# A 32-sequence attention with a routed gate, one core: another order in the step, another passage between its stages, constant products at the start, a shared ending

## The chip, the cores and the metric
The kernel runs on one core of a Trainium2 chip. The metric is the device time of one execution in microseconds (us), lower is better. The core's engines run side by side, each through its own queue in program order, and meet at semaphores: PE (TensorE, matmuls; PEld is its weight load), DVE (VectorE), ACT (ScalarE), POOL (GpSimd) and SP, whose queue issues the DMAs here. "Granted clock" is the share of its full 2.4 GHz that TensorE was given in a stretch: 1.0, or 0.5, which is 1.2 GHz.

## What is computed
For x of shape [32, 256, 128] (B sequences, T tokens, D features) and xn = layernorm(x), cut to what matters:

```python
q = (xn @ wq).reshape(B, T, 2, 4, 128)               # 2 groups of 4 heads
k = einsum(xn @ wk_down, wk_up); v = einsum(xn @ wv_down, wv_up)   # 32 latent columns per group
scores = einsum(q, k) * 128**-0.5                    # causal, 256 x 256 for each of 8 heads
s = (softmax(scores) @ v).reshape(B, T, 1024) @ wo
sel = argmax(gelu(xn[:, -1] @ Wp1 + bp1) @ Wp2 + bp2)             # one of 8 experts per sequence
h = gelu(xn @ W1[sel] + b1[sel]); r = h @ W2[sel] + b2[sel]
g = silu(xn + 0.3 * (r @ Wo + bo))
out = x + s * g
```

## The kernel before
Weights are first folded together on PE (W2 with Wo, wq with wk_up, wv_up with wo), while a small chain picks each sequence's expert. What follows are two stages, each written as steps `s` in which every engine works on several sequences at once, each at another phase. The step functions are `step1(s, ...)` and `step2(s, ...)`, one of each per engine. `run` unrolls the first steps (up to `FIRST1` or `FIRST2`), loops over four steps a turn (`CYC` buffers), and unrolls the last ones. `join` interleaves stage one's last `LEFT` steps with stage two's first `BEGUN`.

**Stage one** (steps 0 to 37): layernorm, transposed sequence xT (L913), h (L923), v (L933), the expert's output (L945); the gate of all 32 sequences and xT, split into two f16 parts, stay in SBUF. DVE, POOL and PE also scale the query and key weights by a chain counted in `kq_dve` (`key_units_on_queries`, `query_units`, `unit_roots`, `scaled_queries`), tied to steps 3 to 5.

**Stage two** (steps 0 to 40), for sequence b:
- step b: PE forms `queries` and `keys` (L1038 to L1040, f16 in three products); ACT copies the leading part (q_hi L600, k L616), DVE subtracts for the rest (q_lo L852, k L858). SP stacks them into `q_stack` and `k_stack` for the score matmuls, the queries of two sequences at a time, eight DMAs behind each other (L353, L355).
- step b+3: six units of `scores` (L1096, L1098), each followed by a maximum on DVE (L830). Unit u reuses the bank of unit u-2, so it waits for that maximum.
- step b+4: PE turns the maxima (L1108), ACT writes them as `m_row` (L588), two DMAs put them into `q_stack` (L337). With them PE forms the scores again, transposed and shifted, in six tiles t (`shifted`, L1123, L1124, L1127); ACT takes the exponent (L569); for t = 2 and 5 POOL cuts what lies above the diagonal (L467).
- each tile is rounded to f16 by ACT (`leading`, L578, into p_hi), and the remainder p_lo = probs - p_hi is taken by DVE for t = 0 and 3 (L823) and by POOL for t = 1, 2, 4 and 5 (L478). Tiles 0 to 2 belong to group 0, 3 to 5 to group 1. For the last two sequences DVE takes all six.
- step b+5: `weighted` products with v (L1147 to L1149) for group 0 and, at the step's end, group 1. The first of a pair of heads waits for its tile's remainder: in group 1 for tiles 3, 4 and 5 in turn.
- later: division on DVE (L840, L844), transposition (L1071), copy (yT, L624), projection (L1079), times the gate on DVE (L883, `sg_ok`), plus x on POOL (L490, `res_ok`), and a store of two sequences (L397).

In a step b stands for "s minus the lag", so in one step POOL handles the remainders of s-5, the sum with x of s-7 and a cut of s-4. Two lines name the order in which ACT rounds the tiles, by which POOL and DVE wait:

```python
ROUNDED = (1, 2, 0, 3, 4, 5)
def rounded(b, t):
    return PU * b + ROUNDED.index(t) + 1
```

Names in the trace: `big` holds probs, p_hi and p_lo; `zth` is the buffer of the sum; `xb` that of the gated product.

## Time and profile before
| | before |
|---|---|
| median of 3 executions | 422.92 us (422.07, 422.92, 423.17) |
| the profiled execution | 421.77 us |
| its span, first to last instruction | 419.9 us |
| PE / PEld busy | 382.7 us (91%) / 320.4 us (76%) |
| DVE busy | 336.6 us (80%) |
| ACT busy | 321.5 us (77%) |
| POOL busy | 272.9 us (65%) |

The span divides into the folding of the weights (PE's first instruction starts at 8.43 us), stage one from about 28 us, the passage to stage two from about 107 to 131 us, stage two's regular steps up to about 393 us, and the ending. In a row of the trace the time from one instruction's start to the next one's start says how long the engine needs for it; the printed length of a matmul is longer, since matmuls overlap. A bracket at a row's end gives the idle time before it and who ended it.

### The profile page before, as it was taken

What the parts mean: (1) busy time and instruction counts of PE and PEld (TensorE: products, weight loads), DVE (VectorE), ACT (ScalarE), POOL (GpSimd) and SP (SyncE); (2) the same over time, 40 slices, a digit from 0 to 9 for tenths busy, and PEclk for the clock granted to TensorE, in tenths of its full rate; (3) what the DMA queues carried; (4) which work ended last, traced back from release to release, by engine and by line L of the source; (5) the groups of instructions that cost most, each with busy time, mean ns of one, the idle gap of its engine ahead of it and who ended that gap; (6) DMA issues with size and microseconds to landing.
All of it is one profiled execution on the core that took longest, in us unless ns stands there. A gap on an engine that the chain in (4) does not pass through costs nothing.

```text
span 419.9 us, 15123 instructions
## 1 busy us (share of the span) xinstructions
PE 382.7 (91%) x4772; PEld 320.4 (76%) x4772; DVE 336.6 (80%) x860; ACT 321.5 (77%) x718; POOL 272.9 (65%) x364
## 2 busy tenths in 40 slices
PE   0989999999878999999999999999999999999764
PEld 0868999999745678887888877888878888876553
DVE  3558999998576888888788887888878888788761
ACT  1345778877618899898988989989899898988760
POOL 4215777676103878778877788877887778887521
PEclk9988999999979999999999999999999999999985
DMA  8433555565133333234242343323434234342110
GB/s 249 126 121 131 169 189 184 175 195 183 38 90 77 98 82 92 84 89 112 76 121 82 85 111 95 99 82 85 110 87 108 82 84 115 83 116 76 46 33 25
DMA packets 50953, 45.02 MB, mean 107 GB/s; under 512 B 5939, under 2 KB 40548, under 8 KB 50916
## 3 DMA queue, kind: packets, MB, share of 16 engines
q1 hardware_dynamic: 47650, 42.39, 36.0%
q10 hardware_dynamic: 3266, 2.16, 1.8%
q8 instruction: 20, 0.33, 0.3%
q14 instruction: 17, 0.14, 0.1%
HBM read 11.80 MB, written 4.19 MB: 38 GB/s over the span
## 4 chain that ended last, share of the span: by engine, by line
PE 61%; POOL 17%; issue 6%; ACT 5%; DVE 4%; DMA 2%; SPq 2%; POOLq 1%; ACTq 0%; DVEq 0%
POOL big L478 16%; PE bank L1096 8%; PE bank L945 7%; PE bank L923 6%; PE bank L1079 5%; PE bank L1098 5%; PE bank L1147 4%; PE bank L1123 4%; PE bank L1149 3%; PE bank L1148 3%; PE bank L933 3%; ACT big L569 2%; PE bank L1124 2%; PE bank L913 2%; PE bank L1127 2%
## 5 line engine op out<-in xcount | busy, mean ns | idle before, releaser
L478 POOL TENSOR_TENSOR big<-big 128x512 f16<-128x512 f32 x120 | 150.4, 1266 | 4.2 <-ACT big L578 1.6
L830 DVE TENSOR_REDUCE neg_max<-bank 128x2 f32<-128x512 f32 (+1 forms) x192 | 130.6, 684 | 24.5 <-PE bank L1098 23.2
L569 ACT ACTIVATE big<-bank 128x512 f32<-128x512 f32 x192 | 112.2, 594 | 24.7 <-PE bank L1124 24.2
L578 ACT CAST big<-big 128x512 f16<-128x512 f32 x192 | 114.1, 614 | 0.0
L1147 PE MATMUL bank<-v_w,big 128*128 128x33 f16 x768 | 68.4, 178 | 11.0 <-POOL big L478 6.0
L1147 PEld LDWEIGHTS bank<-v_w,big 128*128 128x128 f16 x768 | 61.2, 96 | 22.2 <-POOL big L478 8.7
L1096 PE MATMUL bank<-k_stack,q_stack 96*128 96x128 f16 (+1 forms) x512 | 73.8, 249 | 4.2 <-DMA q_stack<-q_lo 2.4
L467 POOL TENSOR_SCALAR_AFFINE_SELECT big<-big 128x512 f32<-128x512 f32 x64 | 40.7, 637 | 47.5 <-ACT big L569 47.5
L1149 PE MATMUL bank<-v_w,big 128*128 128x33 f16 x768 | 67.9, 177 | 0.0
L1148 PE MATMUL bank<-v_w,big 128*128 128x32 f16 x768 | 67.9, 177 | 0.0
L1148 PEld LDWEIGHTS bank<-v_w,big 128*128 128x128 f16 x768 | 60.2, 96 | 0.9
L1098 PE MATMUL bank<-causal,identb 128*128 128x256 bf16 (+1 forms) x192 | 60.4, 315 | 0.0
L1149 PEld LDWEIGHTS bank<-v_w,big 128*128 128x128 f16 x768 | 60.0, 96 | 0.0
L823 DVE TENSOR_TENSOR big<-big 128x512 f16<-128x512 f32 x72 | 57.3, 804 | 1.8 <-ACT big L578 1.8
L490 POOL TENSOR_TENSOR zth<-xb,x_in 128x256 f32<-128x256 f32 x32 | 24.1, 754 | 42.0 <-DVE xb L883 41.0
L1123 PE MATMUL bank<-q_stack,k_stack 97*128 97x512 f16 x128 | 48.5, 379 | 1.3 <-ACT big L569 1.0
L1096 PEld LDWEIGHTS bank<-k_stack,q_stack 96*128 96x128 f16 x512 | 38.4, 98 | 14.1 <-DVE neg_max L830 4.7
L1079 PEld LDWEIGHTS bank<-U,xT 128*128 128x128 f32 x256 | 35.0, 200 | 2.7 <-ACT xT L624 1.5
L1079 PE MATMUL bank<-U,xT 128*128 128x128 f32 x256 | 35.9, 285 | 0.7 <-ACT xT L624 0.7
L945 PE MATMUL bank<-big 128*128 128x128 f32 x256 | 35.7, 282 | 0.0
L540 ACT ACTIVATE big<-bank,big 128x256 f32<-128x256 f32 x64 | 26.8, 470 | 11.3 <-PE bank L923 11.3
L923 PE MATMUL bank<-xT,big 128*128 128x256 f32 x128 | 35.1, 399 | 0.1
(167 smaller groups left out, 785.6 us busy)
## 6 DMA issues: line engine op xcount, KB each, us to landing
big<-big SPq DMA_DIRECT2D x32, 321.0 KB, 2.7
q_stack<-q_hi SPq DMA_DIRECT2D x64, 128.0 KB, 2.5
x_in<-L_attn_x SPq DMA_DIRECT2D x32, 128.0 KB, 2.3
q_stack<-q_lo SPq DMA_DIRECT2D x64, 64.0 KB, 2.2
x_in<-L_attn_x SPq DMA_DIRECT2D x16, 256.0 KB, 3.1
out<-zth SPq DMA_DIRECT2D x16, 256.0 KB, 3.1
v_w<-v_all SPq DMA_DIRECT2D x16, 132.0 KB, 2.1
k_stack<-k_parts SPq DMA_DIRECT2D x30, 64.0 KB, 2.1
```

Source lines behind the costliest of these rows:

```text
L478: nc.gpsimd.tensor_tensor(p_lo[:, b % 2, t, :], probs[:, t, :], p_hi[:, b % 2, t, :], ALU.subtract).then_inc(lo_rest, 1)
L569: nc.scalar.activation(probs[:, t, :], bank[4 + t % 2][:, :], ACT.Exp).then_inc(exp_ok, 1)
L578: nc.scalar.copy(p_hi[:, b % 2, t, :], probs[:, t, :]).then_inc(p_hi_ok, 1)
L830: nc.vector.tensor_reduce(neg_max[:, b % 2, blk, R * g + heads.start:R * g + heads.stop], bank[2 + u % 2][:, :].rearrange("p (h k) -> p h ...
L945: last = mm(bank[4 + b % 2][:, D * j:D * j + D], hT[:, b % 2, f, 128 * j:128 * j + 128], wsel[:, b % CYC, W2O_AT + D * f:W2O_AT + D * f + ...
L1079: last = mm(bank[7][:, D * j:D * j + D], yT[:, g, 128 * j:128 * j + 128], U[:, g, :], start=(g == 0), stop=(g == G - 1))
L1096: mm(at[:, width * i:width * i + width], q_stack[0:KR, r, c, g, 128 * blk:128 * blk + 128], k_stack[0:KR, g, kc, 0:width], start=(i == 0), ...
L1098: mm(at[:, :].rearrange("p (h k) -> p h k", k=width)[:, :, 128 * blk:128 * blk + 128], identb[:, :], causal[:, 0:n, :], start=False, stop= ...
L1123: mm(at[:, :], keys, q_stack[0:KM, 2 * part:2 * part + 2, c, g, :], start=True, stop=False)
L1147: mm(at, hi, v_lead, start=(n == 0), stop=False)
L1148: mm(at[:, 0:L], hi, v_rest, start=False, stop=False)
L1149: last = mm(at, lo, v_lead, start=False, stop=(n == len(pieces) - 1))
```

## The change
All of it is order, waits and a few added instructions; the products computed are the same.
1. **Start.** `occupied(n)` issues n matmuls of constants (128x512, bf16, into bank 5, which nobody reads): 11 before PE waits for the first small weights, 2 and 1 in the next two waits.
2. **Weights' units.** The chain of `kq_dve` is tied to steps 5 to 7 instead of 3 to 5 (`KQ_READ`), and DVE does its `step1(3)` ahead of it.
3. **Passage.** Queries 0 and 1 and keys 0, 1 and 2 are formed in stage one's steps 9 to 12, now unrolled (`FIRST1` is 14); queries 2 and 3 and key 3 (`OPENED` is 4) between its last steps (`opened`). Stage two's step 3 begins with the scores. DVE's last gates and v remainders move behind queries 2 and 3, two gates and v_kept's last into step 3. ACT takes one exponent of a single element (`warm`) between the stages.
4. **Step of stage two.** On ACT: the maxima's row first, both exponents next, then `leading` 0 and 4, the queries, `leading` 3 and 5. On POOL: the remainders of tiles 4 and 5 stand ahead of the sum with x.
5. **Ending.** For the last two sequences DVE takes tiles 1, 0, 4 and 3, POOL 2 and 5. The last sequence's maxima are turned inside step 34 (unit 6) instead of at step 35's start, its sum with x is DVE's, and the last two sequences are stored one by one.

```diff
-        def join(step1, step2):
+        def join(step1, opened):
             for k in range(LEFT):
                 step1(B + LAGS1 - LEFT + k, 0, 0, False)
-                if k < BEGUN:
-                    step2(k, 0, 0, False)
+                if k < 2:
+                    opened(k)
...
         LEFT, BEGUN = 5, 3
-        LAGS1, FIRST1 = 6, 10
+        LAGS1, FIRST1 = 6, 14
         LAGS2, FIRST2 = 9, 10
...
-        KQ_READ = {4: 8, 6: 12}
+        KQ_READ = {6: 8, 8: 12}
+        Q_EARLY, K_EARLY = {9: (0,), 11: (1,)}, {10: (0, 1), 12: (2,)}
+        OPENED = 4
...
+        ENDING = B - 2
+
+        def at_end(b, looped):
+            return not looped and b >= ENDING
...
+        END_LEAD, END_REST = (1, 0, 4, 3), (2, 5)
...
+        ROUNDED = (1, 2, 0, 4, 3, 5)
...
+                    if not looped and b == B - 2:
+                        sp.wait_ge(res_ok, B - 1)
+                        sp.dma_start(out_v[b:b + 1, :, :, :].rearrange("e p j d -> p e j d"), res[:, c:c + 1, :, :]).then_inc(out_last[0], 16)
+                        sp.wait_ge(res_last, 1)
+                        sp.dma_start(out_v[b + 1:b + 2, :, :, :].rearrange("e p j d -> p e j d"), res[:, c + 1:c + 2, :, :]).then_inc(out_last[1], 16)
...
+                    if at_end(b, looped) and t not in END_REST:
...
+                if live(s - 5, looped):
+                    remainder(s - 5, PU - 2)
+                    remainder(s - 5, PU - 1)
                 b = s - 7
-                if live(b, looped):
+                if live(b, looped) and (looped or b < B - 1):
...
-                if live(s - 5, looped):
-                    remainder(s - 5, PU - 2)
-                    remainder(s - 5, PU - 1)
...
+                if not looped:
+                    for b in Q_EARLY.get(s, ()):
+                        query_lead(b, 0, 0)
+                    for b in K_EARLY.get(s, ()):
+                        key_lead(b, 0, 0, False)
...
+            def opened(k):
+                query_lead(2 + k, 0, 0)
+                if k == 1:
+                    key_lead(3, 0, 0, False)
...
-                if live(s - 5, looped):
-                    exponent(s - 5, PU - 2)
-                b = s - 4
-                if live(b, looped):
+                def row_of_maxima(b):
                     act.wait_ge(mT_ps, b + o + 1)
                     if b >= 1:
                         for done in m_stacked[(b - 1) % 2]:
                             act.wait_ge(done, 16 * (uses(b - 1, w, 2) + 1))
                     nc.scalar.mul(m_row[:, :], bank[0][0:H, 0:T], 1.0 / M_UNIT).then_inc(m_row_ok, 1)
+
+                if live(s - 4, looped) and (looped or s - 4 < B - 1):
+                    row_of_maxima(s - 4)
                 if live(s - 5, looped):
+                    exponent(s - 5, 4)
+                    exponent(s - 5, 5)
                     leading(s - 5, 0)
-                    exponent(s - 5, 5)
+                    leading(s - 5, 4)
+                b = s
+                if live(b, looped) and b >= OPENED:
+                    query_lead(b, o, w)
+                if live(s - 5, looped):
                     leading(s - 5, 3)
...
-                    leading(s - 5, 4)
                     leading(s - 5, 5)
...
+                if not looped and s == B + 2:
+                    row_of_maxima(B - 1)
+
+            join(step1, opened)
+            act.wait_ge(dve_const, 1)
+            nc.scalar.activation(warm[:, :], ones_row[:, 0:1], ACT.Exp).then_inc(warm_ok, 1)
             run(act, step2, LAGS2, FIRST2, begun=BEGUN)
...
+                        key_rest(3, 0, False)
+                    if not looped and s == BEGUN and u == 5:
+                        value_rest(B - 1, 0)
+                        gated(B - 2, 0)
+                        gated(B - 1, 0)
+                    if u == 0 and live(s - 5, looped) and at_end(s - 5, looped):
+                        for t in (1, 0):
+                            remainder(s - 5, t)
...
+                        units = {2: (), 4: (4, 3)}[u] if at_end(s - 5, looped) else {2: (0,), 4: (3,)}[u]
...
+                        if not looped and b == B - 1:
...
+                            nc.vector.tensor_tensor(res[:, b % CYC, :, :], sg[:, b % 2, :, :], x_in[:, b % CYC, :, :], ALU.add).then_inc(res_last, 1)
+
+            step1(B + 1, 0, 0, False)
+            query_rest(2, 0, 0)
+            summed(B - 3, 0)
+            gated(B - 4, 0)
+            value_rest(B - 2, 0)
+            summed(B - 2, 0)
+            gated(B - 3, 0)
+            query_rest(3, 0, 0)
+            summed(B - 1, 0)
...
+            def opened(k):
+                pe.wait_ge(xT_lo_ok, B - 1)
+                pe.wait_ge(q_lo_ok, 2 + k)
+                queries(2 + k, 0)
+                if k == 1:
+                    pe.wait_ge(xT_lo_ok, B)
+                    pe.wait_ge(k_lo_ok, 3)
+                    keys(3, 0, False)
...
+                if not looped:
+                    for b in Q_EARLY.get(s, ()):
+                        pe.wait_ge(xT_lo_ok, s - 2)
+                        pe.wait_ge(parts_step, 2)
+                        queries(b, 0)
+                    for b in K_EARLY.get(s, ()):
+                        pe.wait_ge(xT_lo_ok, s - 2)
+                        keys(b, 0, False)
...
+                    if not looped and s - 1 in Q_EARLY:
+                        pe.wait_ge(q_lo_ok, Q_EARLY[s - 1][-1] + 1)
+                    if not looped and s - 1 in K_EARLY:
+                        pe.wait_ge(k_lo_ok, K_EARLY[s - 1][-1] + 1)
...
+            def occupied(n):
+                for _ in range(n):
+                    mm(bank[5][:, :], identb[:, :], causal[:, :, :].rearrange("p r k -> p (r k)"), start=True, stop=True)
+
             pe.wait_ge(pool_const, 2)
+            occupied(11)
...
+            occupied(2)
             pe.wait_ge(last_step, 5)
             tr(bank[6][:, 32:32 + B], xnlast, ident[0:B, 0:B]).then_inc(last_T, 1)
+            occupied(1)
...
-                    if u == 0 and live(s - 4, looped):
+                    if u == 0 and live(s - 4, looped) and (looped or s - 4 < B - 1):
                         maxima_by_head(s - 4)
+                    if u == 6 and not looped and s == B + 2:
+                        maxima_by_head(B - 1)
...
+                    if u == 2 and live(s, looped) and s >= OPENED:
+                        pe.wait_ge(m_row_ok, s + o - 3)
+                        queries(s, o)
...
+            join(step1, opened)
             run(pe, step2, LAGS2, FIRST2, begun=BEGUN)
```

ACT in one step of stage two, before (q_hi are the queries, m_row the maxima, `big<-bank` an exponent, `big<-big` a rounded tile):

```order
L569 ACTIVATE big<-bank4 128x512
L588 ACTIVATE m_row<-bank0 8x256
L578 CAST big<-big 128x512
L569 ACTIVATE big<-bank5 128x512
L578 CAST big<-big 128x512
L600 CAST q_hi<-bank0 128x512
L578 CAST big<-big 128x512 x2
L569 ACTIVATE big<-bank4 128x512
```

And the same place in the changed kernel:

```order
L631 ACTIVATE m_row<-bank0 8x256
L615 ACTIVATE big<-bank4 128x512
L615 ACTIVATE big<-bank5 128x512
L624 CAST big<-big 128x512 x2
L549 CAST q_hi<-bank0 128x512
L624 CAST big<-big 128x512 x2
L615 ACTIVATE big<-bank4 128x512
```

Two rounded tiles (0 and 4) now stand ahead of the queries where tiles 0 and 3 stood, and the maxima's row stands ahead of both exponents.

POOL in such a step, before (`zth<-xb,x_in` is the sum with x, AFFINE_SELECT a cut):

```order
L478 TENSOR_TENSOR big<-big 128x512 x2
L467 AFFINE_SELECT big<-big 128x512
L490 TENSOR_TENSOR zth<-xb,x_in 128x256
L478 TENSOR_TENSOR big<-big 128x512 x2
L467 AFFINE_SELECT big<-big 128x512
```

And now:

```order
L499 TENSOR_TENSOR big<-big 128x512 x2
L488 AFFINE_SELECT big<-big 128x512
L499 TENSOR_TENSOR big<-big 128x512 x2
L514 TENSOR_TENSOR zth<-xb,x_in 128x256
L488 AFFINE_SELECT big<-big 128x512
```

The sum moved behind the second pair of remainders (tiles 4 and 5).

PE's first rows, before:

```order
L952 MATMUL bank7<-ident,x_store 128x32
L953 MATMUL bank7<-ident,x_store 128x32
L954 MATMUL bank7<-ident,x_store 128x8
L956 MATMUL bank7<-ident,x_store 128x8 x2
L959 MATMUL bank6<-ident,x_store 128x32
L961 MATMUL bank6<-x_store 128x32
```

And now:

```order
L1059 MATMUL bank5<-causal,identb 128x512 x11
L1064 MATMUL bank7<-ident,x_store 128x32
L1065 MATMUL bank7<-ident,x_store 128x32
L1066 MATMUL bank7<-ident,x_store 128x8
L1068 MATMUL bank7<-ident,x_store 128x8 x2
L1059 MATMUL bank5<-causal,identb 128x512 x2
L1072 MATMUL bank6<-ident,x_store 128x32
L1059 MATMUL bank5<-causal,identb 128x512
L1075 MATMUL bank6<-x_store 128x32
```

Three groups of constant products were put between and ahead of the transposes.

## Rows read from the trace of the kernel before
**Rows 1.** Page, part 2: granted clock in 40 slices of 10.5 us, in tenths
```profile
PEclk9988999999979999999999999999999999999985
```
**Rows 2.** Waits of PE: waiting line, who ended it; us in total, times, longest
```profile
PE bank L1147 <- POOL big L478: 6.0, 27, 0.3
PE bank L1147 <- DVE big L823: 5.0, 8, 1.3
```
**Rows 3.** Chain that ended last: start us, us, what; projections four steps apart
```profile
211.23 0.89 PE bank L1079 x8
...
246.33 0.89 PE bank L1079 x8
```
**Rows 4.** Timeline of PE, one step: start us, length us, then the instruction
```profile
249.15 0.18 PE L1147 MATMUL bank<-v_w,big 128*128 128x33 f16 x1
...
252.42 0.18 PE L1149 MATMUL bank<-v_w,big 128*128 128x33 f16 x1
252.86 0.19 PE L1147 MATMUL bank<-v_w,big 128*128 128x33 f16 x1 [0.27 <-POOL big L478]
```
**Rows 5.** Timeline of ACT, the same step
```profile
247.35 0.60 ACT L578 CAST big<-big 128x512 f16<-128x512 f32 x1
248.25 0.58 ACT L600 CAST q_hi<-bank 128x512 f16<-128x512 f32 x1 [0.29 <-PE bank L1040]
248.73 1.14 ACT L578 CAST big<-big 128x512 f16<-128x512 f32 x2
```
**Rows 6.** Timeline of POOL, the same step, then step 32
```profile
249.39 0.73 POOL L490 TENSOR_TENSOR zth<-xb,x_in 128x256 f32<-128x256 f32 x1 [1.18 <-DVE xb L883]
250.08 2.73 POOL L478 TENSOR_TENSOR big<-big 128x512 f16<-128x512 f32 x2
...
372.32 2.72 POOL L478 TENSOR_TENSOR big<-big 128x512 f16<-128x512 f32 x2
```
**Rows 7.** Timeline of DVE: two maxima in the passage; a remainder in that step, in step 32
```profile
117.99 1.27 DVE L830 TENSOR_REDUCE neg_max<-bank 128x2 f32<-128x512 f32 x2
...
248.20 0.68 DVE L823 TENSOR_TENSOR big<-big 128x512 f16<-128x512 f32 x1
...
372.67 1.37 DVE L823 TENSOR_TENSOR big<-big 128x512 f16<-128x512 f32 x1
```
**Rows 8.** Timeline of PE, passage between the stages
```profile
107.79 0.27 PE L1038 MATMUL bank<-x_store,A_parts 128*128 128x256 f16 x1
...
108.45 0.27 PE L1038 MATMUL bank<-x_store,wkd_parts 128*128 128x256 f16 x1
...
111.96 1.06 PE L945 MATMUL bank<-big 128*128 128x128 f32 x8
...
133.59 0.38 PE L1096 MATMUL bank<-k_stack,q_stack 96*128 96x256 f16 x2
```
**Rows 9.** Timeline of SP's queue in the passage
```profile
124.83 0.72 SPq L337 DMA_DIRECT2D q_stack<-m_row  x1
...
130.80 0.59 SPq L355 DMA_DIRECT2D q_stack<-q_lo  x1
```
**Rows 10.** Chain that ended last, the passage: a transfer, start and length in us
```profile
117.67 2.13 DMA q_stack<-q_lo
```
**Rows 11.** Windows, stage one: busy us of PE, PEld, DVE, ACT, POOL; clock, DMA
```profile
60.00:70.00 10.00, 10.00 (x77) 9.59 (x77) 9.72 (x42) 8.05 (x25) 7.12 (x17) 1.00 0.58 186
```
**Rows 12.** Timeline of PE, start: transposes of 128x128 twice
```profile
11.40 3.38 PE L968 MATMUL bank<-ident,x_store 128*128 128x128 f32 x16
...
23.32 1.04 PE L1015 MATMUL bank<-ident,x_store 128*128 128x128 f32 x8
```
**Rows 13.** Timeline of POOL, ending: a sum with x beside DVE, the last sum
```profile
397.85 1.10 POOL L490 TENSOR_TENSOR zth<-xb,x_in 128x256 f32<-128x256 f32 x1 [1.57 <-DVE xb L883]
...
416.40 0.72 POOL L490 TENSOR_TENSOR zth<-xb,x_in 128x256 f32<-128x256 f32 x1 [3.72 <-DVE xb L883]
```
**Rows 14.** Timeline of DVE, ending: three remainders of the last but one sequence
```profile
397.68 2.41 DVE L823 TENSOR_TENSOR big<-big 128x512 f16<-128x512 f32 x3
```

More of the change, by code:

```diff
@@ L455, in _ @@
                 step1(s, 0, 0, False)
-                if s == 4:
+                if s == 6:
                     pool.wait_ge(kq_dve, 9)
@@ L925, in step1 @@
                     last.then_inc(h_ps, 1)
-                    if not looped and s in (3, 5):
+                    if not looped and s in (5, 7):
                         units(s)
@@ L1152, in step2 @@
                 ending = not looped and s >= B + 3
-                first = not looped and s == BEGUN
-                if first:
-                    queries(s)
-                    keys(s)
                 for u in range(8):
```

228 lines of the change are left out of this document (113 added, 115 removed).

## The prediction
> **What bounds the kernel now.** I read the page's clock first. TensorE is granted its full clock nearly everywhere; the exceptions are slices 3 and 4 (21 to 42 us), slice 12 (115 to 126 us) and the last two [rows 1]. Next, which engine is full: PE is busy 91% of the span, more than any other. Then the chain that ended last, for the length of a regular step of stage two: projections four steps apart start at 211.23 and 246.33, so a step is 35.10 / 4 = 8.78 us [rows 3]. The waits of PE say what in such a step is not work: the weighted products (L1147) wait for POOL's remainder 27 times, 6.0 us in all, and in eight other places for DVE's, 5.0 us [rows 2]. The reader is to see that the first wait comes once in nearly every regular step, so it is a price per step.
>
> The timeline of one step shows its size. The last product ahead of the wait starts at 252.42 and the next at 252.86, where such products otherwise follow each other within 0.03: 0.41 us are lost. The row prints 0.27 of idle time [rows 4], so 0.14 lies beside it. The mean printed wait is 6.0 / 27 = 0.22, and with the 0.14 it is **0.36 us per step**. The cause is on POOL: its two remainders start at 250.08 and end at 252.81, and ahead of them stands the sum with x, which idled 1.18 us for DVE's product with the gate and took until 250.08 [rows 6]. PE goes on at 252.86, right behind POOL's end.
>
> **The regular steps.** The change swaps these two on POOL and lets ACT round tile 4 ahead of the queries. On ACT five operations (two exponents, the maxima's row, two rounded tiles) stand ahead of q_hi before and after; the second rounding now belongs to tile 4 and ends at 247.95 at the earliest, or up to 0.29 later, by what ACT idles ahead of q_hi, since the row of maxima has to wait for PE first [rows 5]. So POOL can start remainder 4 near 248.3. Tile 5 is rounded where the pair behind the queries ended, 248.73 + 1.14 = 249.87 [rows 5]. POOL needs 2.73 for two remainders, 1.37 each while DVE works beside it [rows 6], so remainder 5 ends near 249.87 + 1.37 = 251.2, and the sum with x (0.73) by 252.0. PE wants tile 5 at 252.45. The margin is 1.2 us, and the wait should go: 27 x 0.36 = **9.7 us**. Bounds: 26 times 0.33 are 8.6, 27 times 0.41 are 11.1. What is next late is PE itself, whose packed step is 8.78 - 0.36 = about 8.4 us. The sum comes to stand behind both remainders, some 1.9 us later than before; only a store waits for it, and it covers this by a step. POOL's cut of tile 2, behind all of them, starts where it did or earlier.
>
> On POOL's swap a rule of the Trainium skill speaks, for which I first give the rows. Alone, DVE's remainder takes 0.68 (at 248.20). At 372.67, 0.35 after POOL started a pair, it takes 1.37 [rows 6, 7], so DVE waits out POOL's operation. In the ending the order is the other way: DVE starts at 397.68, POOL's sum 0.17 later takes 1.10 instead of 0.72 and DVE's first is not stretched much (2.41 for three) [rows 13, 14]. The engine that starts first holds the other off. The changed step puts POOL's remainder 4 near 248.3, and DVE's tile 0 starts at 248.20. The Trainium skill, page *SBUF — State Buffer*, section *Who interferes with whom*, states that a DVE instruction with two SBUF inputs contends with a GpSimd instruction that reads SBUF, and that whoever issues first gets the shared pair for the whole instruction. By that rule, the rows agree; with DVE first the swap costs nothing, with POOL first it is rival B.
>
> **The start.** `occupied` issues its eleven products from POOL's first constants on, while PE is idle until 8.43 us; they end ahead of the small weights, so they delay nothing. What they may give is the clock after them. The sixteen 128x128 transposes at 11.40 take 3.38 us, 0.21 each; eight of the same form at 23.32 take 1.04, 0.13 each [rows 12]. If all sixteen run at the faster pitch, 16 x 0.08 = **1.3 us**. Bounds: 0 (the weights behind them are awaited anyway) to 2.5. The low clock in slices 3 and 4 I take to stay: nothing there is filled by the change. The weights' units, moved from steps 3 to 5 to steps 5 to 7, are the same work in the same queues: 0, bounds -0.7 to +0.7.
>
> **The passage.** Queries and keys cost PE 0.66 and 0.33 us a sequence [rows 8]. Moved into steps 9 to 12, two queries and three keys are 2 x 0.66 + 3 x 0.33 = 2.3 us, and they lie on the path: stage one has PE busy 10.00 of 10 us and DVE 9.72 [rows 11]. I add 2.5. In the join two sequences (2 x 0.99) go and queries 2, queries 3 and keys 3 (1.65) come, 0.33 less. So the last product of stage one (L945), at 111.96 before [rows 8], starts at 111.96 - 0.33 + 2.5 = 114.1, and the scores about 1.0 later, at 115.1, with no wait for stacked queries. DVE follows by 0.7 us and makes six maxima at 0.64 each [rows 7], to about 119.6, and a turn on PE and a copy on ACT later the maxima's DMA can issue, near 120.5. Before it issued at 124.83 [rows 9]: 4.3 us earlier. Why this DMA: the queue issues eight DMAs of queries behind it, the last at 130.80 [rows 9]; with the 2.13 that such a transfer takes [rows 10] it lands at 132.93, and PE reads the queries at 133.59 [rows 8], only 0.66 later. So PE gains between 4.3 and 4.3 + 0.66. I take **4.5 us**, bounds 2.5 (if the half clock of slice 12, which I expect to go with the idle time ahead of it, comes again) and 6.
>
> **The ending.** PE now turns the last maxima inside step 34 and waits there for DVE, which may have a stretched remainder (1.37) and a maximum (0.64) in hand [rows 7]: about +1.1. Against it, PE waits 5.0 us in eight places for DVE's remainders [rows 2]; DVE's six at 0.80 (2.41 / 3) [rows 14] become four, 1.6 us less per sequence, and the maxima's row no longer stands at step 35's start: I count 1.9 of the 5.0. The last sum with x takes POOL 0.72 [rows 13]; on DVE, without the change of engine, some 0.35 less; half the last store, 0.2. Together 1.1 - 1.9 - 0.35 - 0.2 = **-1.3 us**, bounds +0.5 and -4.5.
>
> **Sum.** 9.7 + 1.3 + 4.5 + 1.3 = 16.8 us. The profiled execution took 421.77 us (span 419.9), so one like it would take 405.0. It lay below the three others; their mean with it is 422.48, and 422.48 - 16.8 = **405.7 us**, which I predict for the median.
>
> **Rivals.**
> *A, the forecast.* 405.7, own range 402 to 409.
> *B, POOL gets in first (slower).* Place: DVE's remainder 0 at 248.20, the one that PE reads first, at 249.15 [rows 4, 7]. If remainder 4 starts on POOL ahead of it, DVE waits for POOL's whole operation, which in the rows makes 1.37 of 0.68 with a head start of 0.35, and more with a smaller one: about 0.95 longer. The product at 249.15 has 0.27 to spare (248.88 to 249.15), so PE loses 0.7 a step in place of 0.36: 27 x 0.34 = 9 us slower than before in the steps, and with the other terms (-7.1) about 424.5. It decides from the point where tile 4 is rounded more than some 0.15 us ahead of DVE's start. For it: the earliest end of the rounding, 247.95. Against it: the maxima's row first, which takes most of the 0.29, and a step that settles with DVE ahead.
> *C, half the wait comes back.* ACT is close to full, and a queries or keys copy that comes later, or a DVE remainder stretched by POOL, gives PE a new wait of half the old one: 16.8 - 4.9, so 410.6. For it: before, four parties met within 0.4 us here. Against: the margin of 1.2 us worked out above.
> *D, the low clock goes too.* In slices 3 and 4 and the last two the granted clock is 0.8, 0.8, 0.8 and 0.5 [rows 1]; if the fuller PE keeps it up, 3 us at the start and 2 at the end come on top: 401.
> *E, the passage gives nothing*, since the scores start earlier but PE then waits for the first exponents: 410.2, which C's time covers.
>
> **How the numbers follow.** Chances: A 0.56, B 0.13, C with E 0.16, D 0.15. The range has to leave out at most 2 in 10; B lies apart on the other side and is left out. From D's far end to C's: **399.5 to 412.5**. A measurement of this kernel can tell about 0.3% (1.3 us) from no change; A, C and D lie far beyond it and B just at it, so faster 0.85, within 0.3% 0.05, slower 0.10.
>
> **What the profile after would show.** Right: a regular step of 8.40 us between projections; no group of PE waits for POOL's remainder some 27 times; POOL's sum behind the second pair. Passage: first scores near 115, the maxima's DMA near 120.5, no half clock in slice 12. Start: sixteen transposes in about 2.1 us. Ending: PE waiting about 1 us for a maximum in step 34. Wrong: DVE's remainders at 1.3 us or more in each regular step with PE waiting for them (B), a step of 8.6 with another wait on ACT's or DVE's copies (C), fewer slices below full clock (D).

## The result and the profile after
| | before | changed |
|---|---|---|
| median of 4 executions | 422.5 us (421.77 to 423.17) | 408.18 us (407.16 to 409.71) |
| the profiled execution | 421.77 us | 407.25 us |
| its span | 419.9 us | 405.5 us |
| PE / PEld busy | 382.7 (91%) / 320.4 us (76%) | 376.2 (93%) / 316.4 us (78%) |
| DVE busy | 336.6 us (80%) | 333.8 us (82%) |
| ACT busy | 321.5 us (77%) | 318.7 us (79%) |
| POOL busy | 272.9 us (65%) | 286.9 us (71%) |

The ratio changed to before is 0.9664, 95% interval 0.9622 to 0.9706: some 14.3 us faster. The forecast was 405.7 us, with a range of 399.5 to 412.5. Medians here are of all executions, while ratios and intervals leave out those in the slower of the chip's two states, so a ratio can differ a little from the quotient of two medians.

The granted clock in 40 slices, now of 10.1 us (page, part 2), against [rows 1]:

```profile
PEclk9889999999999999999999999999999999999988
```

Slice 12, which held 0.7 before, is full. The low clock of slices 3 and 4 has moved to slices 2 and 3, and the last two slices show 0.8 and 0.8.

PE's waits in the changed kernel, to be read against [rows 2] (waiting line, who ended it; us, times, longest):

```profile
PE bank L1233 <- DVE xn L913: 5.0, 2, 2.6
...
PE bank L1233 <- DVE big L892: 2.3, 3, 1.4
...
PE bank L978 <- DVE x_store L749: 1.7, 1, 1.7
...
PE bank L1209 <- DMA q_stack<-m_row: 1.5, 1, 1.5
...
PE bank L1194 <- DVE neg_max L899: 1.3, 1, 1.3
```

The wait for POOL's remainder, 27 times before, is gone. What came instead stands, but for one wait, outside the regular steps: two waits for a division (L913) in the ending, one in stage one (L978, the first early queries). The three for DVE's remainders lie at 130.82, 165.21 and 395.98; the one at 165.21 is looked at below.

The chain that ended last gives the regular step, as [rows 3] did:

```profile
187.57 0.89 PE bank L1165 x8
...
195.87 0.90 PE bank L1165 x8
...
229.39 0.89 PE bank L1165 x8
```

Most neighbours lie 8.30 apart (187.57 to 195.87), those across a turn of the loop a little more; from 195.87 to 229.39 four steps take 33.52, 8.38 each, against 8.78.

One step of POOL, DVE and ACT, beside [rows 5 to 7]. POOL:

```profile
240.12 2.69 POOL L499 TENSOR_TENSOR big<-big 128x512 f16<-128x512 f32 x2 [0.40 <-ACT big L624]
242.77 1.18 POOL L514 TENSOR_TENSOR zth<-xb,x_in 128x256 f32<-128x256 f32 x1
```

DVE, the two remainders of the step:

```profile
239.86 0.68 DVE L892 TENSOR_TENSOR big<-big 128x512 f16<-128x512 f32 x1
...
242.58 0.78 DVE L892 TENSOR_TENSOR big<-big 128x512 f16<-128x512 f32 x1
```

DVE starts tile 0 at 239.86, POOL tile 4 at 240.12: DVE is ahead by 0.26 us and takes 0.68. POOL's pair ends at 242.81, just as DVE starts tile 3, so DVE is held for 0.1 only; POOL's sum then takes 1.18 where it took 0.73, and nobody waits for it.

Not every step goes so. Between projections 2 and 3 POOL came first at tile 4 and DVE's tile 0 took twice its time:

```profile
163.36 1.15 POOL L499 TENSOR_TENSOR big<-big 128x512 f16<-128x512 f32 x1 [0.40 <-ACT big L624]
```

```profile
163.65 1.41 DVE L892 TENSOR_TENSOR big<-big 128x512 f16<-128x512 f32 x1
```

PE waits 0.44 us for it at 165.21, and this step takes 9.55 us where a step without it takes 8.30.

Where the time went, from the profiled executions. A mark is the start of a product that both have: the first and the twelfth group of the expert's output (L945, now L1052), and the projections, numbered by sequence.

| from one mark to the next | before, us | after, us | gained | forecast |
|---|---|---|---|---|
| start to first expert output | 34.33 | 31.58 | +2.75 | +1.3 |
| to the twelfth | 28.31 | 32.44 | -4.13 | -2.5 |
| to projection 0 | 87.06 | 80.34 | +6.72 | +7.0 |
| to projection 3 | 26.26 | 26.18 | +0.08 | +1.1 |
| to projection 27 | 209.85 | 200.83 | +9.02 | +8.3 |
| to the end of the span | 34.13 | 34.12 | +0.01 | +1.7 |
| sum | 419.94 | 405.49 | +14.45 | +16.8 |

The forecast's 27 waits of 0.36 us are put where they lie in the trace of before: three ahead of projection 3, 23 between projections 3 and 27, one behind (the sum is that of the unrounded terms). The +7.0 are its 4.5 for the passage and the 2.5 that it spent ahead of the twelfth output.

The rows for the marks, of the changed kernel:

```profile
31.58 0.66 PE L1052 MATMUL bank<-big 128*128 128x128 f32 x4
...
64.02 0.66 PE L1052 MATMUL bank<-big 128*128 128x128 f32 x4
...
144.36 0.50 PE L1165 MATMUL bank<-U,xT 128*128 128x128 f32 x3
...
170.54 0.94 PE L1165 MATMUL bank<-U,xT 128*128 128x128 f32 x7
...
371.37 0.50 PE L1165 MATMUL bank<-U,xT 128*128 128x128 f32 x3
...
400.98 1.16 PE L1165 MATMUL bank<-U,xT 128*128 128x128 f32 x8 [0.67 <-ACT xT L662]
```

and of the kernel before:

```profile
34.33 0.93 PE L945 MATMUL bank<-big 128*128 128x128 f32 x4
...
62.64 0.55 PE L945 MATMUL bank<-big 128*128 128x128 f32 x3
...
149.70 0.39 PE L1079 MATMUL bank<-U,xT 128*128 128x128 f32 x2
...
175.96 0.27 PE L1079 MATMUL bank<-U,xT 128*128 128x128 f32 x1
...
385.81 0.38 PE L1079 MATMUL bank<-U,xT 128*128 128x128 f32 x2
...
413.79 2.07 PE L1079 MATMUL bank<-U,xT 128*128 128x128 f32 x8 [0.68 <-ACT xT L624]
```

### The profile page after: what moved, and what is told of

It is laid out like the page before. It is cut to its first block, busy times and chain, and to the rows that moved or that the text cites. A ratio compares the mean times of both kernels' runs of the same rounds, so it can differ in the third digit from the quotient of the medians.

```text
span 405.5 us, 15079 instructions
## 1 busy us (share of the span) xinstructions
PE 376.2 (93%) x4786; PEld 316.4 (78%) x4786; DVE 333.8 (82%) x857; ACT 318.7 (79%) x719; POOL 286.9 (71%) x367
## 4 chain that ended last, share of the span: by engine, by line
PE 74%; DVE 8%; ACT 5%; issue 4%; SPq 3%; DMA 3%; POOL 2%; ACTq 0%; DVEq 0%; POOLq 0%
PE bank L1182 9%; PE bank L1052 6%; PE bank L1165 6%; PE bank L1209 6%; PE bank L1030 6%; PE bank L1184 5%; PE bank L1233 4%; PE bank L1235 4%; PE bank L1234 4%; PE bank L1157 3%; PE bank L1210 3%; PE bank L1213 3%; PE bank L1040 3%; ACT big L624 2%; PE bank L978 2%
## 5 line engine op out<-in xcount | busy, mean ns | idle before, releaser
L899 DVE TENSOR_REDUCE neg_max<-bank 128x2 f32<-128x512 f32 (+1 forms) x192 | 130.4, 683 | 13.7 <-PE bank L1184 12.1
L615 ACT ACTIVATE big<-bank 128x512 f32<-128x512 f32 x192 | 108.0, 587 | 27.6 <-PE bank L1210 21.8
L624 ACT CAST big<-big 128x512 f16<-128x512 f32 x192 | 111.4, 615 | 0.0
L1182 PE MATMUL bank<-k_stack,q_stack 96*128 96x128 f16 (+1 forms) x512 | 72.4, 245 | 5.5 <-DVE neg_max L899 2.9
L1233 PEld LDWEIGHTS bank<-v_w,big 128*128 128x128 f16 x768 | 60.7, 96 | 15.9 <-issue 7.3
L1233 PE MATMUL bank<-v_w,big 128*128 128x33 f16 x768 | 64.7, 178 | 7.3 <-DVE xn L913 5.0
L1235 PE MATMUL bank<-v_w,big 128*128 128x33 f16 x768 | 64.6, 178 | 0.0
L1234 PE MATMUL bank<-v_w,big 128*128 128x32 f16 x768 | 64.6, 178 | 0.0
L892 DVE TENSOR_TENSOR big<-big 128x512 f16<-128x512 f32 x68 | 55.1, 813 | 8.3 <-ACT big L624 6.3
L1234 PEld LDWEIGHTS bank<-v_w,big 128*128 128x128 f16 x768 | 59.4, 96 | 0.9
L1235 PEld LDWEIGHTS bank<-v_w,big 128*128 128x128 f16 x768 | 59.3, 96 | 0.0
L514 POOL TENSOR_TENSOR zth<-xb,x_in 128x256 f32<-128x256 f32 x31 | 35.5, 1146 | 4.2 <-DVE xb L943 4.2
L1052 PE MATMUL bank<-big 128*128 128x128 f32 x256 | 35.5, 281 | 0.0
L1210 PE MATMUL bank<-causal_t,identb 128*128 128x256 bf16 x128 | 35.2, 275 | 0.0
L1030 PE MATMUL bank<-xT,big 128*128 128x256 f32 x128 | 32.9, 380 | 0.0
```

Source lines behind the costliest of these rows:

```text
L615: nc.scalar.activation(probs[:, t, :], bank[4 + t % 2][:, :], ACT.Exp).then_inc(exp_ok, 1)
L624: nc.scalar.copy(p_hi[:, b % 2, t, :], probs[:, t, :]).then_inc(p_hi_ok, 1)
L899: nc.vector.tensor_reduce(neg_max[:, b % 2, blk, R * g + heads.start:R * g + heads.stop], bank[2 + u % 2][:, :].rearrange("p (h k) -> p h ...
L1052: last = mm(bank[4 + b % 2][:, D * j:D * j + D], hT[:, b % 2, f, 128 * j:128 * j + 128], wsel[:, b % CYC, W2O_AT + D * f:W2O_AT + D * f + ...
L1182: mm(at[:, width * i:width * i + width], q_stack[0:KR, r, c, g, 128 * blk:128 * blk + 128], k_stack[0:KR, g, kc, 0:width], start=(i == 0), ...
L1233: mm(at, hi, v_lead, start=(n == 0), stop=False)
```

## The experiments
Two questions: what in the step makes the gain, and what in the start, the passage and the ending became of the rest. Executions of one kernel lie 2 to 5 us apart here, so small differences are read from the marks, each in one profiled execution, and the large ones from the ratio to the kernel before on the same chip. Experiments 1 to 4, 5 to 8 and 9 to 12 ran on three different chips, and the changed kernel did not run beside them: its ratio is compared with theirs only across chips.

**1. The step: POOL's order alone, on the kernel before.**

```diff
                 if live(s - 5, looped):
+                    remainder(s - 5, PU - 2)
+                    remainder(s - 5, PU - 1)
                 b = s - 7
...
-                if live(s - 5, looped):
-                    remainder(s - 5, PU - 2)
-                    remainder(s - 5, PU - 1)
```

> The kernel before with one edit: POOL takes the remainders of tiles 4 and 5 ahead of the sum with x; ACT's order stays. Theory 1 (what delays tile 5 is the sum, which waits for DVE's product with the gate): tile 4 is rounded near 249.3 and tile 5 near 249.9, so POOL's two remainders end near 252.1, still ahead of PE's 252.45, and nearly the whole wait goes: regular step 8.40 to 8.50 us, total some 7 to 10 us below the kernel before (ratio 0.977 to 0.984). Rival (ACT's order is what counts, tile 4 rounded too late): POOL only starts 0.3 to 0.8 us earlier, PE still waits about half: step 8.6, 4 to 5 us. Port rival: DVE's remainders get longer, step 8.8 or more, no gain.

Measured: 420.3 us, ratio 0.9894 (0.9851 to 0.9937). Projections 3 and 23 of this kernel:

```profile
175.05 0.72 PE L1079 MATMUL bank<-U,xT 128*128 128x128 f32 x5
...
347.44 0.83 PE L1079 MATMUL bank<-U,xT 128*128 128x128 f32 x6
```

The step is (347.44 - 175.05) / 20 = 8.62 us, where the kernel before has 8.76 between the same projections. PE's wait for POOL is gone, and yet only 0.15 of the 0.40 came. PE's weight load now waits for DVE once a step:

```profile
PEld bank L1147 <- DVE big L823: 13.3, 29, 0.7
```

DVE and POOL of this kernel show why:

```profile
249.06 1.39 DVE L823 TENSOR_TENSOR big<-big 128x512 f16<-128x512 f32 x1
```

```profile
247.62 2.28 POOL L478 TENSOR_TENSOR big<-big 128x512 f16<-128x512 f32 x2 [1.28 <-PE bank L1149]
```

POOL's second remainder starts about 248.75, 0.3 ahead of DVE's tile 3, and holds it: 1.39 us instead of 0.68, and PE's products wait for it in place of POOL's. Theory 1 of the expectation had the step at 8.40 to 8.50 and missed; the rival had the size (8.6) with the wrong reason, since PE no longer waits for POOL.

**2. The step: ACT's old order back, POOL's new one kept.**

```diff
+                if live(s - 5, looped):
+                    exponent(s - 5, 4)
                 if live(s - 4, looped) and (looped or s - 4 < B - 1):
                     row_of_maxima(s - 4)
                 if live(s - 5, looped):
-                    exponent(s - 5, 4)
-                    exponent(s - 5, 5)
                     leading(s - 5, 0)
-                    leading(s - 5, 4)
+                    exponent(s - 5, 5)
+                    leading(s - 5, 3)
...
-                    leading(s - 5, 3)
+                    leading(s - 5, 4)
                     leading(s - 5, 5)
```

> The changed kernel with ACT's old order back (exponent, row of maxima, tile 0, exponent, tile 3, queries, tiles 4 and 5); POOL keeps its new order. Theory 1: the step stays at 8.38 to 8.45 us, the total within 1.5 us of the changed kernel (407 to 410). Rival (ACT's order carries a good part): step 8.5 to 8.6, 411 to 414 us.

Measured: 412.33 us, ratio 0.9707 (0.9637 to 0.9777).

```profile
170.03 0.72 PE L1166 MATMUL bank<-U,xT 128*128 128x128 f32 x5
...
342.95 0.72 PE L1166 MATMUL bank<-U,xT 128*128 128x128 f32 x5
```

8.65 us a step, with the pattern of experiment 1: DVE's tile 3 takes 1.39 (at 244.56), and PE's weight loads wait for DVE's remainders once in nearly every step:

```profile
PEld bank L1234 <- DVE big L893: 12.7, 28, 1.5
```

The rival holds, with a step a little above its 8.5 to 8.6: ACT's order carries 0.27 us of the step (8.65 to 8.38) once POOL's order stands. The interval of the total still meets the changed kernel's, so it is the step that shows this.

**3. The step: POOL's old order back, ACT's new one kept.**

```diff
-                if live(s - 5, looped):
-                    remainder(s - 5, PU - 2)
-                    remainder(s - 5, PU - 1)
                 b = s - 7
...
+                if live(s - 5, looped):
+                    remainder(s - 5, PU - 2)
+                    remainder(s - 5, PU - 1)
```

> The changed kernel with POOL's sum with x back ahead of the remainders of tiles 4 and 5; ACT keeps its new order. Theory 1: the wait of PE for POOL's last remainder comes back, since the sum still waits for DVE's product with the gate: step 8.7 to 8.78 us, total 415 to 418 us. Rival (with tile 4 rounded early the sum's place is free): step 8.4, 408 us.

Measured: 416.55 us, ratio 0.9805 (0.9741 to 0.9868). PE's wait is back, in number and in size:

```profile
PE bank L1233 <- POOL big L499: 6.5, 28, 0.5
```

```profile
170.63 0.61 PE L1165 MATMUL bank<-U,xT 128*128 128x128 f32 x4
...
345.99 0.72 PE L1165 MATMUL bank<-U,xT 128*128 128x128 f32 x5
```

The step is 8.77, as in the kernel before (8.76). ACT's order alone is worth nothing; POOL's alone 0.15; the two together 0.40.

**4. The step: rival B's condition made.** ACT rounds tile 4 ahead of tile 0, so that POOL is first.

```diff
-                    leading(s - 5, 0)
                     leading(s - 5, 4)
+                    leading(s - 5, 0)
```

> The changed kernel, but ACT rounds tile 4 ahead of tile 0, so POOL starts its remainder some 0.5 us earlier and DVE finds the port taken. This measures the price of rival B of the prediction. If that price is as forecast, DVE's remainder of tile 0 takes 1.2 to 1.6 us instead of 0.68 and PE's first weighted product waits: step 8.7 to 9.1 us, total 415 to 425 us. If DVE's slack hides it: step 8.38 to 8.45, total 407 to 410 us, with the stretched remainder still seen in the trace.

Measured: 426.8 us, ratio 1.0064 (1.0034 to 1.0094): slower than the kernel before. PE's waits, then a remainder of tile 0 on DVE, of this kernel:

```profile
PE bank L1233 <- DVE big L892: 16.5, 31, 0.9
```

```profile
246.48 1.38 DVE L892 TENSOR_TENSOR big<-big 128x512 f16<-128x512 f32 x1
```

```profile
171.55 0.72 PE L1165 MATMUL bank<-U,xT 128*128 128x128 f32 x5
...
352.98 0.72 PE L1165 MATMUL bank<-U,xT 128*128 128x128 f32 x5
```

POOL's remainder stood at 246.16, DVE's at 246.48: 1.38 us instead of 0.68, and PE waits for it in 31 steps. The step is 9.07 us, inside the expected 8.7 to 9.1; the total is 2 us above the expected range. Half a microsecond in ACT's order turns 14 us of gain into a loss of about 3.

**5 to 7. The start.** The constant products taken out (5); the chain of units back at steps 3 to 5 (6); both (7).

```diff
-            occupied(11)
...
-            occupied(2)
...
-            occupied(1)
```

```diff
-        KQ_READ = {6: 8, 8: 12}
+        KQ_READ = {4: 8, 6: 12}
...
-            step1(3, 0, 0, False)
             key_units_on_queries()
...
-            for s in range(4, FIRST1):
-                if s == 7:
+            for s in range(3, FIRST1):
+                if s == 5:
                     unit_roots()
```

> The changed kernel without its fourteen constant products. In the changed kernel's trace the first product of stage one's expert output (L945 of before) starts at 31.58 us where it started at 34.33, the half clock of 28 to 35 us is gone and lies at 10 to 14 and 20 to 24 instead. Theory (the constant products brought this): the half clock comes back near 28 to 35 us, that product starts near 34 us, the total is 2 to 3 us above the changed kernel. Rival (it is the moved chain of units, whose work no longer stands in steps 3 to 5): the product starts at 31.5 to 32.5 without them too, the total is the same within 1 us.

> The changed kernel with the chain of the weights' units back at steps 3 to 5. In the changed kernel PE waits 1.70 us for DVE in step 9 (the first early queries), behind DVE's 2.4 us of scaling in step 7, and that turn takes 4.95 us instead of 2.42 + 0.66. Theory (the chain costs about the same wherever PE runs at full clock): the fifth such product 1.5 to 2.5 us later than in the changed kernel, the twelfth within 0.7 us of it (64.0 us). Rival (the late place is the dearer, since DVE is full there): the twelfth 1.5 to 2.5 us earlier, near 62 us, and the total by as much.

> Both undone: no constant products, the chain at steps 3 to 5; all else as changed. If the two parts are independent, the start is that of the kernel before (first product of the expert's output near 34.3 us, half clock at 28 to 35) and the twelfth comes near 62.6 us plus what early queries and keys cost before it (2.3 us), 64.9. The total says what the start and the chain together are worth: 0 to 2 us above the changed kernel.

| | median, us | ratio (interval) | first expert output | twelfth | between |
|---|---|---|---|---|---|
| changed | 408.18 | 0.9664 (0.9622 to 0.9706) | 31.58 | 64.02 | 32.44 |
| 5, no constants | 408.28 | 0.9690 (0.9650 to 0.9730) | 31.22 | 63.68 | 32.46 |
| 6, chain early | 407.55 | 0.9676 (0.9630 to 0.9722) | 31.77 | 62.77 | 31.00 |
| 7, both | 414.29 | 0.9797 (0.9671 to 0.9924) | 33.92 | 64.93 | 31.01 |

Without the constants the first output comes at 31.22, not at 34, so the theory of 5 fell: beside the late chain they are worth nothing that the runs can tell. Its rival, the moved chain, isn't shown either, since with the chain early the output comes at 31.77 (6). The timeline of the changed kernel shows both halves of their effect:

```profile
11.31 2.93 PE L1082 MATMUL bank<-ident,x_store 128*128 128x128 f32 x16
...
19.77 3.40 PE L1096 MATMUL bank<-x_store,gate_all 128*128 128x128 f32 x16
```

and that of the kernel without them:

```profile
11.33 3.62 PE L1079 MATMUL bank<-ident,x_store 128*128 128x128 f32 x16
...
20.76 2.05 PE L1093 MATMUL bank<-x_store,gate_all 128*128 128x128 f32 x16
```

The sixteen transposes gain 0.7 with the constants (3.62 to 2.93), and sixteen products at 20 us lose 1.35 (2.05 to 3.40), since the granted clock there is now low. Windows of the changed kernel (columns as in [rows 11]):

```profile
10.00:14.00 4.00, 3.92 (x21) 3.61 (x21) 1.81 (x12) 1.61 (x4) 1.18 (x6) 0.58 1.13 340
...
20.00:24.00 4.00, 3.74 (x19) 3.34 (x19) 0.57 (x1) 1.39 (x4) 0.00 (x0) 0.57 0.00 0
28.00:35.00 7.00, 6.92 (x61) 6.12 (x61) 5.87 (x26) 4.96 (x16) 4.06 (x10) 1.00 0.51 171
```

Neither size is fixed. In the nine profiled executions with constants the transposes take 1.91 us (experiments 6 and 10) to 3.56 (experiment 4), and the low clock at 20 us appears in two of the nine.

Between the marks the chain's late place costs 32.44 - 31.00 = 1.4 us. But the marks cut here in the wrong place. Late, PE waits 1.70 us for DVE behind the first mark (L978 above, behind 2.4 us of scaling); early, that wait is gone and PE waits about as long ahead of the mark, until 29.52 in 6:

```profile
PE bank L1019 <- DVE a_unit L786: 1.9, 1, 1.9
```

Up to the twelfth output the early chain is 1.25 us ahead with constants (62.77 for 64.02) and 1.25 behind without (64.93 for 63.68), and both 6 and 7 have a stretch of half clock behind 30 us that the others lack. So no cost of either place is shown, and the medians of 6 and of the changed kernel are 0.6 apart, which they can't tell.

In 7 both marks came as expected (33.92 and 64.93 for 34.3 and 64.9), but the total of 414.29 us lies 4 us above the expectation; its interval is wide and still meets the changed kernel's. Its profiled execution is 5.0 us longer than the changed kernel's: 0.9 of it lies ahead of the twelfth output, 0.3 between that and projection 0, and the rest behind. Three of its steps ahead of projection 5 take 9.45 to 9.56 us, each with a remainder of DVE stretched to 1.49 us or more, where the changed kernel has one such step. It also has the low clock from 118 to 125, although the passage is the changed one:

```profile
118.00:125.00 7.00, 6.54 (x32) 3.71 (x32) 4.95 (x11) 0.96 (x2) 0.00 (x0) 0.51 0.25 62
```

What puts the low clock there in 7 and not in 5, 6 or the changed kernel stays open. The kernel before and experiment 1, which share 7's start, have it there too.

**8. The passage and the ending alone:** experiments 2, 3 and 7 in one kernel, so that only these two parts of the change are left.

```diff
-        ROUNDED = (1, 2, 0, 4, 3, 5)
+        ROUNDED = (1, 2, 0, 3, 4, 5)
...
-            occupied(11)
...
-        KQ_READ = {6: 8, 8: 12}
+        KQ_READ = {4: 8, 6: 12}
```

> Only the passage and the ending of the change: no constant products, the chain at steps 3 to 5, ACT's and POOL's orders of stage two as before. The regular step is to be 8.76 us, as before. The passage: projection 0 at 149.7 before, with the 2.3 us that early queries and keys cost already in it; the prediction's 4.5 us would put it near 145.2. The ending as in the changed kernel. Total 416 to 419 us: 4 to 6 us below the kernel before. Rival (the passage gains only together with the new orders): within 2 us of the kernel before.

Measured: 417.52 us, ratio 0.9892 (0.9863 to 0.9921), some 4.6 us below the kernel before. The passage and the ending together gain without the new orders, and the rival falls. That it is the passage which gains is read from the marks of the other kernels: from the twelfth output to projection 0 it takes 87.6 us in experiment 1, which has the old passage, and 80.0 in experiment 3, which has the new one and the old step.

**9. The ending: the division ahead of tile 0's remainder.**

```diff
-                        for t in (1, 0):
-                            remainder(s - 5, t)
+                        remainder(s - 5, 1)
                     if u == 0 and live(s - 6, looped):
                         divide(s - 6)
+                    if u == 0 and live(s - 5, looped) and at_end(s - 5, looped):
+                        remainder(s - 5, 0)
```

> The changed kernel; in the last two sequences' steps DVE divides ahead of tile 0's remainder instead of behind it. In the changed kernel PE's first weighted product there waits 2.57 us (step 35) and as long again in step 36 for that division, which stands on DVE behind a remainder that itself waits 2.50 us for ACT's rounding. Theory (the division's place costs 0.75 us a step): from projection 27 to projection 31, 29.6 us in the changed kernel, comes to 28.1; total 1 to 1.5 us less. Rival (ACT's rounding is what PE then waits for): less than 0.3 us.

Measured: 405.19 us, ratio 0.9547 (0.9481 to 0.9614). From projection 27 to 31:

```profile
371.72 0.50 PE L1166 MATMUL bank<-U,xT 128*128 128x128 f32 x3
...
398.60 0.60 PE L1166 MATMUL bank<-U,xT 128*128 128x128 f32 x3 [0.68 <-ACT xT L662]
```

26.88 us, where the changed kernel needs 400.98 - 371.37 = 29.61: 2.7 us, more than the 1.5 expected. Part of it is the clock: the changed kernel's second stretch of half clock (395.7 to 399.1) has no counterpart here, and from projection 30 to 31 it takes 3.05 us for 3.97. Up to projection 30 the gain is 1.8. The two waits for the division are gone.

**10. The ending: the last maxima turned at step 35's start again.**

```diff
-                    if u == 0 and live(s - 4, looped) and (looped or s - 4 < B - 1):
+                    if u == 0 and live(s - 4, looped):
                         maxima_by_head(s - 4)
-                    if u == 6 and not looped and s == B + 2:
-                        maxima_by_head(B - 1)
```

> The changed kernel with the last sequence's maxima turned at step 35's start again. In the changed kernel PE waits 1.26 us (1.42 from start to start) inside step 34 for DVE's last maximum. Theory (the wait is a plain loss): it goes, step 35 gets the turn, the row and its transfer back, which the first shifted product of the last sequence does not need before them: 1.0 to 1.4 us less between projections 27 and 31. Rival (the early turn pays for itself: exponents of the last sequence start earlier): equal or up to 1.5 us more.

Measured: 406.19 us, ratio 0.9578 (0.9509 to 0.9647).

```profile
368.44 0.39 PE L1163 MATMUL bank<-U,xT 128*128 128x128 f32 x2
...
396.66 0.49 PE L1163 MATMUL bank<-U,xT 128*128 128x128 f32 x2 [0.67 <-ACT xT L662]
```

28.22 us between the projections, 1.4 less at the same mean clock (0.88), and PE's wait of 1.3 us for the last maximum is gone. The theory holds: the early turn was a plain loss.

**11. The table load: the one-element exponent (`warm`) taken out.**

```diff
-            nc.scalar.activation(warm[:, :], ones_row[:, 0:1], ACT.Exp).then_inc(warm_ok, 1)
```

> The changed kernel without the one-element exponent between the stages. The table load of 1.28 us then stands ahead of the first exponent again, as in the kernel before, where PE next waited 1.03 us for ACT. Theory: projection 0 comes 0.6 to 1.3 us later than in the changed kernel (144.4), total by as much. Rival (the stacked queries and maxima end last there, PE waits 1.54 us for the transfer of the maxima's row of sequence 1): under 0.3 us.

Measured: 406.72 us, ratio 0.9576 (0.9506 to 0.9645). Its projection 0 lies 79.12 us behind the twelfth expert output (64.03 to 143.15); in the changed kernel it is 80.34. In the other kernels with the new passage and `warm` it is 78.7 to 80.6, so a loss of 0.6 us can't be excluded by one execution each, but none is seen. Its ratio is as low as that of experiment 10, so on this chip the totals of 9 and 10 show no gain of their own either; their marks do. That the load hides behind the transfers is the rival's reason and is not shown.

**12. Together:** 6, 9 and 10 in one kernel.

> The changed kernel with three edits at once: the chain of units at steps 3 to 5 (alone it brought the twelfth product of the expert's output from 64.0 to 62.8 us), DVE's division ahead of tile 0's remainder in the last two sequences (alone it brought projections 27 to 31 from 29.6 to 26.9 us), and the last maxima turned at step 35's start (alone: 28.2 us). If they are independent: twelfth product near 62.8, projections 27 to 31 near 25.5 us, total 5 us below the changed kernel's 408.2, so 402 to 404, ratio to the kernel before 0.948 to 0.958. If the two edits of the ending pay for the same wait: 26.9 us there, 404 to 405.

Measured: 403.4 us (401.69 to 405.18), ratio 0.9522 (0.9481 to 0.9562), below the kernel before and, across chips, below the changed one. The marks:

```profile
372.28 0.39 PE L1163 MATMUL bank<-U,xT 128*128 128x128 f32 x2
...
398.82 0.38 PE L1163 MATMUL bank<-U,xT 128*128 128x128 f32 x1 [0.67 <-ACT xT L662]
```

26.54 us is only 0.34 less than with the division alone, but at unlike clocks: from projection 30 to 31 it takes 3.97 us here and 3.05 in experiment 9. From projection 27 to 30 the changed kernel takes 25.64 us, experiment 9 1.8 less, experiment 10 1.4 less and this kernel 3.1 less, nearly the sum. So the two edits of the ending pay for different waits (the first expectation, whose total of 402 to 404 us came as well). Its first expert output came at 33.59, with the same start as experiment 6 (31.77): that mark varies without an edit. PE now waits in the ending for DVE's remainders:

```profile
PE bank L1231 <- DVE big L889: 6.4, 6, 1.9
```

## Why the prediction was right, and where it missed
**The regular steps.** The step of the forecast was 8.40 us; measured 8.38. Its 23 waits between projections 3 and 27 are 8.3 us; measured 9.0. The price per step (0.36 for 0.40) and PE as the next bound were right. The working named the sum with x as the cause and ACT's early rounding as what makes room for POOL. Experiments 1 to 3 bear this out only together: the sum's place alone gives 0.15. What the prediction did not see is the second half of the mechanism: POOL's pair must also be over before DVE starts tile 3, or it doubles that remainder (1.39). ACT's order brings the pair forward to end at 242.81, 0.2 behind DVE's start at 242.58, and DVE loses 0.1. "The sum with x (0.73)" took 1.18, at no cost. The three steps ahead of projection 3 gained 0.1 us in place of 1.1, because of the one long step.

**Rival B** was rightly priced. In the steady steps its condition, POOL ahead of DVE at tile 0, did not occur: DVE led by 0.26 us at 239.86, where the prediction had put POOL near 248.3 and DVE at 248.20. With the condition made, the step is 9.07 (forecast 9.1) and the total 426.8 (forecast 424.5). But it did occur now and then among the first steps, once in the changed kernel (9.55 us for 8.30). The kernels with both new orders show no such step (experiment 6) to three (7 and 9) in an execution, which may be part of why executions lie apart; the prediction took "a step that settles" for all of them. That the engine that starts first holds the other off was seen in both directions: 1.38 for DVE behind POOL, 1.18 for POOL's sum behind DVE. The Trainium skill says in *SBUF — State Buffer*, *Who interferes with whom*: "Issue order, not op shape, decides who blocks." These rows agree. Rivals C and E did not come: the step is 8.38 and not 8.6, and the passage gave its gain.

**The passage.** From the twelfth output to projection 0 it gave 6.7 us for the 7.0 of the forecast (4.5 and the 2.5 spent earlier). The scores start at 113.29 (115.1 forecast), the maxima's row is sent at 118.90 (120.5). The half clock of slice 12 went too, but the reason given, the idle time ahead of it, isn't borne out: experiment 7 has the new passage and the half clock again, and takes 80.60 us there for 80.34. In that execution the gain does not hang on the clock, for which the lower bound had set 2 us aside. What PE waits for next is the same kind of transfer (1.5 us for m_row). Experiment 7 gives the cost of the early queries and keys: 64.93 - 62.64 = 2.29 for the 2.3 worked out. From mark to mark it is 31.01 - 28.31 = 2.70, so this size is good to about half a microsecond.

**The start and the weights' units.** Up to the twelfth output the forecast was 1.3 - 2.5 = -1.2 us, and -1.4 was measured. That the sum agrees is luck. The 1.3 was to come from transposes at the fast pitch, 2.1 us for sixteen; they took 2.93 (3.38 before), and a low clock at 20 to 24 us took more than that back. The low clock of 28 to 35 us, which I had assumed to stay, was absent; so far rival D came true. It lies elsewhere or is absent from one profiled execution to the next, so I don't put it down to an edit. The term of 0 for the weights' units, bounds -0.7 to +0.7, is neither confirmed nor refuted: the chain's wait moved from one side of the first mark to the other, and what is left changes sign between the two pairs of kernels.

**The ending: the term that missed.** Forecast +1.3, with one wait of the steps +1.7, measured 0.0. The wait of 1.1 us for the last maximum came (1.26) and was rightly counted as a loss. "I count 1.9 of the 5.0" failed: of the 5.0 us of waits for DVE's remainders 1.4 are left in the ending, but two waits of together 5.0 us for the division (L913) took their place, because the division stands behind a remainder that waits 2.50 us for ACT:

```profile
382.52 0.70 DVE L892 TENSOR_TENSOR big<-big 128x512 f16<-128x512 f32 x1 [2.50 <-ACT big L624]
```

From projection 27 to 31 the changed kernel is 1.6 us slower than the one before (29.61 for 27.98). It wins these back after projection 31, by DVE's last sum and by final projections at full clock (1.16 us for 2.07). The clock is not the edit's doing: experiment 5 has the same ending and 2.07 again.

The misses are -0.2 (up to the twelfth output), -0.3 (passage), -1.0 (first three steps), +0.7 (steps) and -1.7 (ending): 16.8 became 14.45 us, and 405.7 became 408.2.

## What to carry to other kernels
When an instruction waits ahead of others in a queue, moving it behind them is cheap to try, but ask first which operation of the other engine the freed work will now meet: here the same move gave 0.15 us a step alone, 0.40 with a second edit, and with two roundings in the other order a loss. Where two engines hold each other off, look at which one starts first, in the first steps too and not only in a steady one: here 0.5 us in one start moved the step from 8.38 to 9.07. An instruction that waits for a late engine should not stand ahead of one that an early engine needs, as the division in the ending did: moving it there was worth 2.7 us between two marks, part of it a stretch of low clock. A mark divides a gain by place and not by cause: when a wait moves across it, add up both sides first.

## What the runs showed of the hardware
The low clock moved without any edit near it. The half clock of 28 to 35 us in the kernel before (7 us) is absent in the changed kernel and in experiment 5, shorter in others, and present at 27 to 31 in experiment 1, whose start is that of the kernel before.

The pitch of the first transposes follows the granted clock. In the changed kernel the clock is 0.5 from 10.0 to 13.4 us, and they follow each other in 0.21 us up to the eleventh, at 13.43, and in 0.11 behind it. In experiments 6 and 10, at full clock from the start, all sixteen follow in 0.11. In the kernel before and in experiments 1, 5 and 7 the trace's record of the clock begins only at 14.4, 13.7 and (5 and 7) 15.7 us, and the pitch is 0.21 up to there or to the last of the sixteen, although a window of that stretch prints 1.00: ahead of the first entry the printed clock is not a measured one.

A remainder on DVE and a remainder or sum on POOL, each with two operands in SBUF, did not run beside each other. DVE's took 0.68 us alone and 1.38 to 1.41 when POOL's (1.16) had started 0.3 us earlier; POOL's sum took 0.73 alone and 1.18 when DVE had started first.
